# Rows of two norm stages kept in SBUF by the stages that make them, and an embedding table made in a later norm stage

### What is the reference?

```python
edge_index = jnp.stack([src, dst])
h = jnp.maximum(_layernorm(x, axis=-1), 0.0)
x = x + _L0_gnn_ref(h, edge_index, ...)      # ends in: concatenate([x, out2], -1) @ Wu + bu
h = jnp.maximum(_layernorm(x, axis=-1), 0.0)
x = x + _L1_gnn_ref(h, W1, b1, W2, b2, edge_index)
h = jnp.maximum(_layernorm(x, axis=-1), 0.0)
x = x + _L2_gnn_ref(h, edge_index, ...)
h = jnp.maximum(_layernorm(x, axis=-1), 0.0)
x = x + _L3_gnn_ref(h, node_type_3, edge_index, edge_type_3, node_emb, w_rel1, w_root1, ...)

def _L1_gnn_ref(x, W1, b1, W2, b2, edge_index):      # A: normalized adjacency with loops
    h = relu(A @ (x @ W1) + b1)
    return A @ (h @ W2) + b2

def _L3_gnn_ref(x, node_type, ...):
    h = jnp.concatenate([x, node_emb[node_type]], axis=-1)
    ...                                              # products of node_emb with w_root1 and w_rel1
```

### Which lines change?

- The update product writes its sums into a resident buffer `x_kept` ([125, 10, 768]) instead of `fin`, and stores to DRAM from it; "t3" takes `x_kept` as its rows and loads none.
- The convolution writes the sums of its last column group into a resident buffer `x_rows`, and stores them from it. Its first two groups still go through `fin` to DRAM; their 512 columns are loaded back into `x_rows` by one transfer, issued when the last group's products are done and ahead of that group's loads of the old x. "t5" takes `x_rows` and loads none.
- The embedding table is made in "t5" instead of "t3". Its weights are loaded at the start of "t5" instead of in "t2", and its products come in steps 6 to 9 of that stage instead of 1 to 4.

```diff
@@ turn_rows: the argument ahead and its load are taken out
-                if ahead:
-                    ahead.load(sp)
@@ norm_rows
             def _(sp):
+                if tables:
+                    tables.load(sp)
...
-                    elif given is not None and t == 0:
+                    elif given is not None and gain_given is not None and t == 0:
                         dve.wait_ge(k.x_in, 16 * (NT + 2))
...
-                    if tables and 3 <= i < 7:
-                        tables.combine(dve, (2 * i - 6, 2 * i - 5))
+                    if tables and 8 <= i < 12:
+                        tables.combine(dve, (2 * i - 16, 2 * i - 15))
...
-                    if tables and 2 <= i < 6:
-                        tables.round_up(act, (2 * i - 4, 2 * i - 3))
+                    if tables and 7 <= i < 11:
+                        tables.round_up(act, (2 * i - 14, 2 * i - 13))
...
-                    if tables and 1 <= i < 5:
-                        tables.multiply(pe, (2 * i - 2, 2 * i - 1))
+                    if tables and 6 <= i < 10:
+                        tables.multiply(pe, (2 * i - 12, 2 * i - 11))
@@ split_products
+        def finished(j, t):
+
+            return jobs[j].keep[:, t] if kept else fin[:, t % 2, :width(j)]
...
-                                sp.dma_start(outs[:, t - 1], fin[:, (t - 1) % 2, :width(j)]).then_inc(stored[(t - 1) % 2], 16)
+                                sp.dma_start(outs[:, t - 1], finished(j, t - 1)).then_inc(stored[(t - 1) % 2], 16)
...
-                    if f >= 2:
+                    if f >= 2 and not kept:
                         dve.wait_ge(stored[f % 2], 16 * (f // 2))
-                    out = fin[:, t % 2, :width(j)]
+                    out = finished(j, t)
@@ convolve
+        def finished(g, t):
+
+            at, w = last.groups[g]
+            if keep is not None and g == len(last.groups) - 1:
+                return keep[:, t, at:at + w]
+            return fin[:, t % 2, :w]
...
                     if spare is not None and s.c == 0 and s.g == 0:
                         sp.wait_ge(unit_done, next(q.unit for q in steps if q.layer == s.layer and q.kind != "V") + 1)
+                    if keep is not None and s.c == 0 and s.g == len(layer.groups) - 1:
+                        for n in range(2):
+                            sp.wait_ge(stored[n], 16 * NT * s.g // 2)
+                        sp.wait_ge(v_done, NT * next(q.v + 1 for q in reversed(steps) if q.kind == "V"))
+                        sp.dma_start(keep[:, :, :at], outs[:, :, :at]).then_inc(kept_in, 16)
                     for t, _, _ in layer.units(s.g, s.c):
                         f = NT * s.g + t
                         if f >= 2:
...
-                            sp.dma_start(outs[:, t - 1, at:at + w], fin[:, (f - 1) % 2, :w]).then_inc(stored[(f - 1) % 2], 16)
+                            sp.dma_start(outs[:, t - 1, at:at + w], finished(s.g, t - 1)).then_inc(stored[(f - 1) % 2], 16)
...
                     sp.wait_ge(stored[slot], 16 * NT * len(last.groups) // 2)
+                if keep is not None:
+                    sp.wait_ge(kept_in, 16)
...
-                                    dve.tensor_tensor(fin[:, f % 2, :w], row, xin[:, f % 2, :w],
+                                    dve.tensor_tensor(finished(s.g, t), row, xin[:, f % 2, :w],
                                                       ALU.add).then_inc(fin_made, 1)
@@ build
-        tables = EmbTables(nc, k, ctx, (nc.sbuf_usable_end - 4 * (4 * (D + 128) + 8) - NT * 2 * 97 * 4) // 32 * 32 - 32, w["L3_node_emb"],
-                           w["L3_w_root1"], w["L3_w_rel1"], ew_dram)
+        x_kept = nc.alloc_sbuf_tensor_at("x_kept", [P, NT, D], F32, offset=(nc.sbuf_usable_end - NT * D * 4) // 32 * 32)
...
-                turn_rows(nc, k, "t2", 192, v1, o_t, size=96, bias=w["L0_b2"], ahead=tables)
+                turn_rows(nc, k, "t2", 192, v1, o_t, size=96, bias=w["L0_b2"])
...
-                                    out=x_dram[:, c]) for c in chunks(D, 384)])
+                                    out=x_dram[:, c], keep=x_kept[:, :, c]) for c in chunks(D, 384)])
...
+            x_rows = nc.alloc_sbuf_tensor_at("x1_rows", [P, NT, D], F32, offset=(nc.sbuf_base + 31) // 32 * 32)
...
-            norm_rows(nc, k, "t3", D, x_dram, h_hi, "plain", low=h_lo, table=tables)
+            norm_rows(nc, k, "t3", D, x_dram, h_hi, "plain", low=h_lo, given=x_kept)
...
-                            x=x_dram, out=x_dram)], h_hi, h_lo, raw_slots=2, w_slots=8)
+                            x=x_dram, out=x_dram)], h_hi, h_lo, raw_slots=2, w_slots=8, keep=x_rows)
...
-                norm_rows(nc, k, "t5", D, x_dram, h_t, "plain")
+                tables = EmbTables(nc, k, s1, (nc.sbuf_usable_end - 4 * (4 * wide + 8)) // 32 * 32, w["L3_node_emb"],
+                                   w["L3_w_root1"], w["L3_w_rel1"], ew_dram)
+                norm_rows(nc, k, "t5", D, x_dram, h_t, "plain", given=x_rows, table=tables)
```

More of the change, by code:

```diff
@@ L479, in turn_rows @@
 def turn_rows(nc, k, tag, width, rows, ht, ln=False, relu=False, gain=None, extra=(), x_out=None, relu2=None,
-              emb=None, ht2=None, gain2=None, size=128, low=None, table=None, bias=None, ahead=None):
+              emb=None, ht2=None, gain2=None, size=128, low=None, table=None, bias=None):
     two_rounds = bool(relu2) or ht2 is not None
@@ L1128, in __init__ @@
     def __init__(self, w, to, bias=None, count=None, pre=None, post=None, fin=None, out=None, x=None, v=None,
-                 dots=(), at=None, more=None):
-        self.dots, self.at, self.more = dots, at, more
+                 dots=(), at=None, more=None, keep=None):
+        self.dots, self.at, self.more, self.keep = dots, at, more, keep
         self.w, self.to, self.bias, self.count, self.pre, self.post = w, to, bias, count, pre, post
@@ L1232, in split_products @@
             acc = sb("acc", [P, NT if relations else 2, cw], F32)
-            fin = sb("fin", [P, 2, cw], F32)
+            kept = finals and finals[0].keep is not None
+            fin = sb("fin", [P, 2, cw], F32) if not kept else None
         bias = sb("bias", [P, 2, cw], F32) if biased else None
@@ L1402, in _ @@
                         sp.wait_ge(fin_made, f + NT)
-                        sp.dma_start(outs[:, NT - 1], fin[:, (NT - 1) % 2, :width(j)]).then_inc(stored[(NT - 1) % 2], 16)
+                        sp.dma_start(outs[:, NT - 1], finished(j, NT - 1)).then_inc(stored[(NT - 1) % 2], 16)
                 if finals:
@@ L2647, in schedule, with convolve @@
     return steps
-def convolve(nc, k, tag, layers, hi, lo, raw_slots, w_slots, node_type=None, ew_dram=None, top=None, spare=None):
+def convolve(nc, k, tag, layers, hi, lo, raw_slots, w_slots, node_type=None, ew_dram=None, top=None, spare=None, keep=None):
     cw = max(w for layer in layers for _, w in layer.groups)
@@ L2713, in convolve @@
         stored = [sem(f"stored{n}") for n in range(2)]
+        kept_in = sem("kept_in")
         rest_all_made = sem("rest_all_made")
@@ L2878, in rows_io @@
                         sp.wait_ge(fin_made, f)
-                        sp.dma_start(outs[:, NT - 1, at:at + w], fin[:, (f - 1) % 2, :w]).then_inc(stored[(f - 1) % 2], 16)
+                        sp.dma_start(outs[:, NT - 1, at:at + w], finished(s.g, NT - 1)).then_inc(stored[(f - 1) % 2], 16)
                 if ew_dram is not None:
@@ L3100, in _ @@
                                 if layer.fin == "relu_add_x":
-                                    dve.scalar_tensor_tensor(fin[:, f % 2, :w], row, 0.0, xin[:, f % 2, :w], ALU.max,
+                                    dve.scalar_tensor_tensor(finished(s.g, t), row, 0.0, xin[:, f % 2, :w], ALU.max,
                                                              ALU.add).then_inc(fin_made, 1)
                                 else:
-                                    dve.tensor_tensor(fin[:, f % 2, :w], row, xin[:, f % 2, :w],
+                                    dve.tensor_tensor(finished(s.g, t), row, xin[:, f % 2, :w],
                                                       ALU.add).then_inc(fin_made, 1)
```

### What does the profiler show before the change?

One profiled execution on the slowest core, in us unless ns is written; L12 is line 12 of the kernel. 1 busy time (PEld: TensorE's weight loads), 2 busy tenths in 40 slices (PEclk: granted clock), 3 DMA queues, 4 the chain that ended last, 5 costly groups with the idle time before them and its releaser, 6 DMA issues. The chain is left out here.

```text
span 3826.2 us, 54301 instructions
## 1 busy us (share of the span) xinstructions
PE 3257.8 (85%) x21324; PEld 3095.4 (81%) x21324; DVE 1708.0 (45%) x3362; ACT 1160.4 (30%) x2078; POOL 540.0 (14%) x693
## 2 busy tenths in 40 slices
PE   7756787796996769993877969999999999999898
PEld 7745776685996668883875569999999999999898
DVE  6766875753332686656666722212231212311112
ACT  3352332323443423233323511223231212312222
POOL 0001000011110451112420011011111212111110
PEclk9968895797998889995888989999999999999999
DMA  2221200132112221102232122323322322222312
GB/s 81 63 36 28 52 7 15 34 108 74 36 51 79 68 37 44 48 29 70 60 74 84 50 75 58 85 69 87 94 79 56 83 61 78 60 59 63 101 54 70
DMA packets 290385, 235.39 MB, mean 62 GB/s; under 512 B 116598, under 2 KB 276284, under 8 KB 290077
## 3 DMA queue, kind: packets, MB, share of 16 engines
q1 hardware_dynamic: 177127, 165.62, 16.2%
q10 hardware_dynamic: 112950, 65.63, 6.2%
HBM read 197.25 MB, written 33.96 MB: 60 GB/s over the span
## 5 line engine op out<-in xcount | busy, mean ns | idle before, releaser
L3161 PE MATMUL psum<-p_w_hi,h_lo 128*125 128x384 f32 (+1 forms) x1680 | 532.9, 317 | 43.1 <-POOL p_w_lo L2930 31.6
L3162 PE MATMUL psum<-p_w_lo,h_hi 128*125 128x384 f32 (+1 forms) x1680 | 530.7, 316 | 0.0
L3164 PE MATMUL psum<-p_w_hi,h_hi 128*125 128x384 f32 (+1 forms) x1680 | 530.2, 316 | 0.0
L3222 PE MATMUL psum<-p_c_st,p_v_lo 125*128 125x312 f32 (+1 forms) x1800 | 511.4, 310 | 15.9 <-ACT p_c_st L2989 15.9
L2306 PE MATMUL psum<-v,g_e 125*125 125x193 f32 (+4 forms) x2320 | 428.9, 345 | 100.3 <-DVE g_e L2106 100.1
L3222 PE MATMUL psum<-p_c_st,p_v_hi 125*128 125x312 f32 (+1 forms) x1800 | 509.4, 309 | 0.0
L2306 PEld LDWEIGHTS psum<-v,g_e 125*125 125x125 f32 x2320 | 387.8, 203 | 132.6 <-DVE g_e L2106 54.7
L2989 ACT CAST p_c_st<-p_c 125x624 fp32r<-125x624 uint16 (+2 forms) x450 | 285.7, 679 | 395.3 <-DMA p_c<-c_dram 216.8
L3161 PEld LDWEIGHTS psum<-p_w_hi,h_lo 128*125 128x125 f32 x1680 | 315.4, 188 | 48.7 <-POOL p_w_lo L2930 29.1
L3071 DVE TENSOR_TENSOR p_v_lo<-psum,p_v_hi 125x384 fp32r<-125x384 f32 (+1 forms) x210 | 109.0, 520 | 549.0 <-ACT p_v_hi L3005 549.0
L3222 PEld LDWEIGHTS psum<-p_c_st,p_v_lo 125*128 125x128 f32 x1800 | 338.6, 191 | 17.9 <-ACT p_c_st L2989 17.9
(11 more groups left out here) (282 smaller groups left out, 5782.2 us busy)
## 6 DMA issues: line engine op xcount, KB each, us to landing
p_c<-c_dram ACTq DMA_DIRECT2D x45, 761.7 KB
p_w_raw<-in_L_gnn_w_rel_dram SPq DMA_DIRECT2D x96, 192.0 KB
p_c<-c_dram ACTq DMA_DIRECT2D x30, 610.4 KB
p_c<-c_dram ACTq DMA_DIRECT2D x15, 766.6 KB
p_w_raw<-in_L_gnn_W_dram SPq DMA_DIRECT2D x84, 128.0 KB
c_dram<-counts SPq DMA_DIRECT2D x15, 610.4 KB
p_scale<-inv_dram SPq DMA_DIRECT2D x54, 156.0 KB, 5.3
t_rows<-x_dram SPq DMA_DIRECT2D x20, 375.0 KB
```

What stands on the lines that cost most here:

```text
L3161: pe.matmul(prod, lo[:, b, cols], w_hi[:, slot, :w], start=(b == 0), stop=False)
L3162: pe.matmul(prod, hi[:, b, cols], w_lo[:, slot, :w], start=False, stop=False)
L3164: ins = pe.matmul(prod, hi[:, b, cols], w_hi[:, slot, :w], start=False, stop=end)
L3222: return pe.matmul(ps[:, 2 + u % UB, :n], v[:, b, off:off + size], counts_at[:, :n], start=start, stop=stop, skip_group_check=True)
```

### What were the times without the change?

| | |
|---|---|
| time before | 3830.61 us, median of 3 (3829.78 to 3834.81) |
| profiled execution | 3828.04 us, span 3826.2 us |
| TensorE busy, share of the span | 3257.8 us, 85% |
| VectorE | 1708.0 us, 45% |
| ScalarE | 1160.4 us, 30% |
| GpSimd | 540.0 us, 14% |
| HBM read, written | 197.25 MB, 33.96 MB |

### Faster or slower?

Change in run time: -0.23%.

The changed kernel takes 3823.58 us (median of 20 runs) where the kernel before takes 3832.81 us (20 runs): ratio 0.9977, 95% interval 0.997 to 0.9984, so 9 us or 0.23% faster. The profiled execution took 3823.64 us, span 3821.8 us. The time lies in the stated range, but the forecast was no change, and the kernel got faster by more than the measurement is uncertain.

What follows compares the result with a forecast made beforehand. It took one load or a chain of small steps, not TensorE, to set the end of the changed stretches. -12 - 6 + 20 = +2 us; forecast 3831 us, 8 in 10 between 3816 and 3841.

Steps and rivals of the forecast that it cites:

- The read-back holds up the addends, +20 us: Convolution's end: loading 2.56 MB ahead of the last group's addends delays the first final add, moving the end about 20 us.
- The rival, that the transfer overlaps the addend loads: Convolution's end: read-back overlaps the addend loads, so the convolution ends where it did; total 3813 us, no chance of its own.
- The first norm stage, -12 us: First norm stage: without loads and table, statistics start at about 873 and the last come at about 893, 12 us less.
- The second norm stage, -6 us: Second norm stage: resident rows save 14 us, the table moved in costs about 6 plus 2, leaving 6 us less.
- 14 us for resident rows: Second norm stage: resident rows start 5.5 us sooner and go at 2.2 us instead of 3.15, 14 us less in all.
- 8 for the table: Second norm stage: table costs ScalarE, VectorE and a slow TensorE 6 us in four steps, its last store about 2 more.
- The sum: Whole kernel: -12 - 6 + 20 = +2 us, each term uncertain by several; within 0.2% given 0.51.

Runs made afterwards that it cites:

- first half alone: Kernel before plus only the update product keeping its rows for the first norm stage, table still made there: 3831.46 us, ratio 0.9964 (other chip, before 3844.5).
- second half alone: Kernel before plus only the convolution's kept group and read-back, resident rows in second norm stage, table in first: 3845.42 us, ratio 1.0006 (before 3844.5).

### Why the prediction failed on the size of two gains and held on the read-back

The main cause of the measured 9 us: the first norm stage loses 15.7 us, by resident rows and without the table, the second loses 14.1 us, by resident rows and in spite of the table, while the convolution, at whose end two thirds of the rows are loaded back for the second, grows by 21.7 us. With that transfer left out the kernel was 31.5 us faster than before instead of 9. The gain is that of the first half: with the first half alone the kernel was 13.8 us faster, with the second half alone it came out even (+2.3 us, between -1.2 and +5.8).

Point by point:

- The read-back holds up the addends, +20 us. This was right. The prediction took 21 us of transfer and 2.5 us of start-up; the first final add ran 23.5 us after the issue (1194.00 - 1170.47), after a wait of 20.62 us, and the stretch from the last product to the last final add grew by 19.6 us (the convolution as a whole by 21.7). The rival, that the transfer overlaps the addend loads, did not hold, and it did not hold on a queue of its own either: issued by ScalarE, it still made the convolution 17.9 us longer, since both streams then shared the same third of the transfer engines (busy share 0.34 and 125 GB/s together).
- The first norm stage, -12 us. The prediction took out the loads and the table and let the ten rows follow each other at the 2.2 us read from the last two. The steps were judged rightly, the size was not: the stage lost 15.7 us. The steady pitch came out at 2.1 us, but the first four rows go at 1.2 us: VectorE has only their statistics to make until the split of the first turned row falls to it too. That head start is where about 3 us of the difference lie.
- The second norm stage, -6 us, is the step that failed most: the stage lost 14.1 us. The prediction set 14 us for resident rows against 8 for the table, and both were off. Resident rows alone are worth 18.5 us: with the second half of the change alone, and so no table in this stage, it took 22.4 us instead of 40.9. The pitch of 2.2 us was carried over from the first norm stage, where VectorE also splits each row (1.0 us). Here it is 1.84 us, set by ScalarE, which is busy in 5.00 of the 5 us from 1229 to 1234; over nine rows that is about 3 us. The head start of the first four rows (1.2 us each) is worth about 3 us more, and the steps after the last statistics give 1.7 us of it back (8.9 us against 7.1 before). The table costs 4.4 us (26.8 against 22.4) and not 8: ScalarE's last copy ends 3.1 us later after the stage's start, where the prediction had 6 for the four steps, and the next stage's first load follows that copy 1.2 us later than without the table, where it had 2 for the last store. The prediction priced the products on a slow TensorE. The granted clock was 0.50 (the 1.2 GHz level) all through this stage before the change; after it, the products of the first of the table's four steps ran at that level (2.73 us), those of the next at the 2.4 GHz level (1.67 us), and the clock was 0.90 over the whole stretch with the table. How much of the 8 us went wrong by the clock no run isolates.
- The sum. -12 - 6 + 20 = +2 was forecast as no change; -15.7 - 14.1 + 21.7 = -8.1 is what the trace has. Both gains were undersized, by 3.7 and 8.1 us, and the read-back by 1.7: in both norm stages the head start of the first rows was left out, and in the second a pitch of another stage was used and the table was priced too high.

The move of the table brought nothing by itself: beside resident rows the table costs 2.9 us in the first norm stage (32.1 us with it, 29.2 without) and 4.4 us in the second, so by these single traces the move cost about 1.5 us.

### What carries over to other kernels?

When a load-bound stage loses its loads, its new time is not the last pitch seen in the trace times the rows: add up each engine's work per row in that very stage, and let the first rows run ahead. A buffer that cannot be written as the data is made, and has to be filled by a transfer that can only start near the stage's end, can give back what it saves: with the second half of the change alone, reading two thirds of the rows back made the convolution 19.4 us longer and the norm stage 18.5 us shorter. No run here issued the read-back earlier. Before a transfer is moved to another queue, look at the busy share of the transfer engines: here it was a third with transfers waiting, and it stayed a third with two queues at work.

### What did the runs show of the hardware?

- A transfer of 125 partitions kept a third of the 16 transfer engines busy (share 0.33, 128 GB/s), and the share was still 0.34 when it came from ScalarE's queue beside loads from SyncE's. A transfer of 120 partitions, with one of 5 behind it, kept nearly all of them busy (share 0.96 to 1.00) at about 200 GB/s. By an estimate from these numbers that is 128 / 5 = 26 GB/s for each engine in the first case and 200 / 15 = 13 in the second, so three times the engines gave 1.6 times the rate. The Trainium skill, page "DMA: Bandwidth & Descriptors", section "Why a DMA increments its semaphore by 16 and not by 1", states that a transfer gets the largest number of engines up to 16 that divides the size of its slowest dimension on both sides. By that rule it is 5 for 125 partitions and 15 for 120, and the shares agree. What limits the wider transfer no run here shows.
- TensorE's granted clock differed between two stages that both norm and turn ten resident rows: 0.50 over the whole first norm stage (14.9 us busy of 24.5); in the second 0.50 over the first 6 us (2.3 us busy), 0.84 over the next 5, and 0.90 over the 15 us with the table's products (12.2 us busy). The transposes of a row took 1.51 us at the low level and 0.86 us at the high one, and with the second half of the change alone, where rows at both levels follow each other, the pitch was 1.84 us at either: ScalarE set it.
